# Graph attention with residual layer norm: two mask transpositions moved forward on the load queue, and the last batch's normaliser and applies dealt out anew

**Trace summary.** The page is one execution under the profiler, slowest core; times in us unless marked ns, Lnnn a source line. Parts: engine busy times, 40 slices in busy tenths (PEclk is TensorE's granted clock), DMA queues, the critical chain, the costliest instruction groups (busy, mean ns, idle before and its releaser), DMA issues.

```text
span 717.4 us, 18443 instructions
## 1 busy us (share of the span) xinstructions
PE 694.1 (97%) x5416; PEld 665.7 (93%) x5416; DVE 561.7 (78%) x1297; ACT 528.8 (74%) x1018; POOL 566.9 (79%) x702
## 2 busy tenths in 40 slices
PE   7799999999999999999999999999999999999795
PEld 6699999999999999999999999999999999999694
DVE  4697888778697887878778797887878788786664
ACT  5677787777777776877778778777868778776664
POOL 2656579697896979879797997979979697987971
PEclk9999999999999999999999999999999999999998
DMA  4985557669575685956668585686857659485622
GB/s 132 273 264 173 177 170 194 200 194 236 171 211 195 167 254 157 246 176 179 214 179 231 175 228 182 172 237 169 258 158 197 213 156 263 142 225 142 166 59 89
DMA packets 149729, 136.77 MB, mean 191 GB/s; under 512 B 84160, under 2 KB 133312, under 8 KB 149696
## 3 DMA queue, kind: packets, MB, share of 16 engines
q1 hardware_dynamic: 147968, 136.35, 66.2%
q10 hardware_dynamic: 1728, 0.01, 0.1%
HBM read 100.67 MB, written 16.78 MB: 164 GB/s over the span
## 4 chain that ended last, share of the span: by engine, by line
PE 91%; POOL 3%; DMA 2%; DVE 1%; issue 1%; ACT 0%; ACTq 0%; SPq 0%; POOLq 0%; DVEq 0%
PE ps_o L867 50%; PE ps_scores L845 27%; PE ps_sT L830 7%; PE ps_x L855 4%; PE ps_sT L831 3%; POOL y L441 1%; POOL bits L424 1%; DMA maskT<-bits 1%; DMA x_rows<-in_x_dram 1%; DMA a_cols<-in_L_gnn_a_rel_dram 0%; DVE ax_lo L666 0%; DVE xT_lo L663 0%; POOL x_hi L430 0%; POOL x_lo L432 0%; PE ps_o L875 0%
## 5 line engine op out<-in xcount | busy, mean ns | idle before, releaser
L867 PE MATMUL ps_o<-x_hi,pT_hi 128*128 128x258 f32 x1024 | 299.3, 292 | 5.1 <-POOL x_lo L432 5.1
L867 PE MATMUL ps_o<-x_hi,pT_lo 128*128 128x258 f32 x1024 | 290.5, 284 | 0.0
L867 PE MATMUL ps_o<-x_lo,pT_hi 128*128 128x258 f32 x1024 | 289.5, 283 | 0.0
L545 ACT ACTIVATE leaky<-ps_scores,steep_c 128x256 f32<-128x256 f32 (+2 forms) x192 | 111.7, 584 | 157.8 <-PE ps_scores L845 156.6
L424 POOL TENSOR_SCALAR bits<-adj_rows 128x1024 bf16<-128x1024 int32 x128 | 141.7, 1107 | 91.5 <-PE ps_sT L831 65.1
L867 PEld LDWEIGHTS ps_o<-x_hi,pT_hi 128*128 128x128 f32 x1024 | 194.5, 190 | 6.7 <-POOL x_lo L432 5.4
L867 PEld LDWEIGHTS ps_o<-x_lo,pT_hi 128*128 128x128 f32 x1024 | 195.0, 190 | 0.6
L867 PEld LDWEIGHTS ps_o<-x_hi,pT_lo 128*128 128x128 f32 x1024 | 194.1, 190 | 0.0
L657 DVE TENSOR_TENSOR pT_lo<-probs,pT_hi 128x1024 fp32r<-128x1024 f32 x128 | 174.8, 1366 | 18.2 <-ACT pT_hi L510 10.1
L510 ACT ACTIVATE pT_hi<-probs 128x1024 fp32r<-128x1024 f32 x128 | 134.6, 1052 | 11.2 <-PE ps_o L867 11.2
L845 PE MATMUL ps_scores<-xT_hi,ax_hi 128*128 128x384 f32 (+2 forms) x384 | 132.1, 344 | 7.4 <-DVE ax_lo L666 6.8
(11 more groups left out here) (84 smaller groups left out, 938.4 us busy)
## 6 DMA issues: line engine op xcount, KB each, us to landing
adj_rows<-in_adj_dram SPq DMA_DIRECT2D x128, 512.0 KB, 4.4
x_prep<-in_x_dram SPq DMA_DIRECT2D x64, 256.0 KB, 2.9
x_rows<-in_x_dram SPq DMA_DIRECT2D x64, 256.0 KB, 3.0
out_dram<-y SPq DMA_DIRECT2D x30, 512.0 KB, 3.3
maskT<-bits SPq DMA_TRANSPOSE x128, 3.1
out_dram<-y SPq DMA_DIRECT2D x1, 768.0 KB, 3.7
out_dram<-y SPq DMA_DIRECT2D x1, 256.0 KB, 3.4
a_cols<-in_L_gnn_a_rel_dram ACTq DMA_DIRECT2D x2, 2.5 KB, 2.9
```

The costliest lines, as they stand in the source:

```text
L545: act.activation(blocks_of_row(half, row, column, count), ps_scores[:, score_bank(n), 0:count * P].rearrange("p (c i) -> p c i", i=P), ACT ...
L867: last = pe.matmul(ps_o[:, q % 2, 0:DS], left[:, q % 2, a, :], right[:, half, a, :], start=(a == 0 and m == 0), stop=(a == TILES - 1 and m ...
```

**Timings so far.**

| | before |
|---|---|
| median of three runs | 722.49 us (721.73 to 722.66) |
| profiled execution, its own time | 719.49 us |
| its span | 717.4 us |
| TensorE matmul busy | 694.1 us (97%) |
| VectorE / ScalarE / GpSimd busy | 561.7 / 528.8 / 566.9 us |
| TensorE busy from 100 to 690 us | 584.87 us of 590 |
| share of the chain that ended last: TensorE / GpSimd / DMA / VectorE | 91 / 3 / 2 / 1% |
| last store (256 KB), issue to landing | 3.4 us |
| last-but-one store (768 KB), issue to landing | 3.7 us |
| the two last stores' issues on the sync queue | from 712.03 us, 1.40 us together |

**Reference program.**

```python
e_struct = einsum('bid,bjd,rd->bijr', x, x, a_rel)
e_time   = einsum('bijt,rt->bijr', cos(adj[..., None] * time_w), t_rel)
e        = leaky_relu(e_struct + e_time, negative_slope=0.2)
alpha    = softmax(where(1 <= adj <= 5, e[..., adj - 1], -9e15), axis=-1)
out      = layernorm(x + einsum('bij,bjd->bid', alpha, x), axis=-1)
```

**Change tried.** At the start, the sync queue issues the transpositions of the masks of tiles 0 and 1 in steps -4 and -3 instead of -3 and -2, and in each of these steps ahead of that step's adjacency load (tiles 3 and 4) instead of behind it. The x-preparation load of step -4 stays in front.

At the end, the normaliser of the last batch moves from VectorE to GpSimd, as in the earlier batches: two small tensor_scalar instructions (negative mean, variance) and one power per part in place of VectorE's 12. The apply becomes (y + negative mean) * rstd. GpSimd applies tiles 0 and 1, VectorE tiles 2 to 5, ahead of VectorE's handling of the attention output of tile 127 (`step(ALL + 1)`), and then tiles 6 and 7. ScalarE applies none. The two stores are the same, each behind its own part.

```diff
@@ sync
                 if q % 2 == 0 and present(q + LOADED, loop):
                     load_prep(q + LOADED, loop)
+                ahead = loop is None and q in (-TURNED - 1, -TURNED)
+                if ahead:
+                    turn_mask(q + TURNED + 1, loop)
                 if present(q + ADJ_LOADED, loop):
                     load_adj(q + ADJ_LOADED, loop)
-                if present(q + TURNED, loop):
+                if present(q + TURNED, loop) and not ahead and not (loop is None and q == 1 - TURNED):
                     turn_mask(q + TURNED, loop)
...
             for k, (first, last) in enumerate(LAST_PARTS):
-                sp.wait_ge(applied, ALL - TILES + sum(len(tiles) for tiles in POOL_APPLIES[:k + 1]))
-                sp.wait_ge(applied_by_act, sum(len(tiles) for tiles in ACT_APPLIES[:k + 1]))
+                sp.wait_ge(last_applied_by_pool, POOL_LAST)
+                sp.wait_ge(last_applied, last - POOL_LAST)
@@ gpsimd
+            def normaliser_of_last(part):
+                first, last = LAST_PARTS[part]
+                pool.wait_ge(y_ready, ALL - TILES + last)
+                pool.tensor_scalar(shift[:, 1, first:last], row_sums[:, TILES + first:TILES + last], -1.0 / D, None, ALU.mult).then_inc(last_mean_ready, 1)
+                pool.wait_ge(squared_ready, ALL - TILES + last)
+                pool.tensor_scalar(squared[:, 1, first:last], squared[:, 1, first:last], 1.0 / D ** 3, EPS, ALU.mult, ALU.add).then_inc(last_var_ready, 1)
+                pool.wait_ge(last_var_ready, part + 1)
+                pool.tensor_tensor(rstd[:, 1, first:last], squared[:, 1, first:last], minus_half[:, first:last], ALU.pow).then_inc(last_norm_ready, 1)
...
             steps(pool, step, -PREP, ALL)
-            step(ALL, None)
-            for c in POOL_APPLIES[0]:
-                apply_norm(ALL - TILES + c, None)
-            step(ALL + 1, None)
-            for c in POOL_APPLIES[1]:
-                apply_norm(ALL - TILES + c, None, part=1)
+            normaliser_of_last(0)
+            pool.wait_ge(last_mean_ready, 1)
+            pool.wait_ge(last_norm_ready, 1)
+            for c in range(POOL_LAST):
+                pool.tensor_scalar(y[:, 1, c, :], y[:, 1, c, :], shift[:, 1, c:c + 1], rstd[:, 1, c:c + 1], ALU.add, ALU.mult).then_inc(last_applied_by_pool, 1)
+            normaliser_of_last(1)
             check_batch(B - 1, None)
@@ scalar
             step(ALL + 2, None)
-            apply_last(0)
-            apply_last(1)
@@ vector
+            def apply_last(part):
+                first, last = LAST_PARTS[part]
+                dve.wait_ge(last_mean_ready, part + 1)
+                dve.wait_ge(last_norm_ready, part + 1)
+                for c in range(max(first, POOL_LAST), last):
+                    dve.tensor_scalar(y[:, 1, c, :], y[:, 1, c, :], shift[:, 1, c:c + 1], rstd[:, 1, c:c + 1], ALU.add, ALU.mult).then_inc(last_applied, 1)
...
             step(ALL, None)
-            normaliser_of_last(0)
+            apply_last(0)
             step(ALL + 1, None)
-            step(ALL + 2, None)
-            normaliser_of_last(1)
+            apply_last(1)
             find_suspects()
```

More of the change, by code:

```diff
@@ L89 @@
 LAST_PARTS = [(0, 6), (6, 8)]
-POOL_APPLIES = [(4, 5), (6,)]
-ACT_APPLIES = [(0, 1, 2, 3), (7,)]
+POOL_LAST = 2
 PAIR = 16
@@ L161, in relation_attention @@
         out_of_bounds = sb("out_of_bounds", [P, 2 * TILES + 1])
-        newton_last = sb("newton_last", [P, TILES])
         suspect = sb("suspect", [P, 2])
@@ L244, in relation_attention @@
         check_step = sem("check_step")
-        last_step = sem("last_step")
+        last_mean_ready = sem("last_mean_ready")
+        last_var_ready = sem("last_var_ready")
         norm_step = sem("norm_step")
@@ L249, in relation_attention @@
         applied = sem("applied")
-        applied_by_act = sem("applied_by_act")
+        last_applied = sem("last_applied")
+        last_applied_by_pool = sem("last_applied_by_pool")
         suspect_step = sem("suspect_step")
@@ L433, in split_x, with apply_norm @@
                                    ALU.subtract).then_inc(x_lo_ready, 1)
-            def apply_norm(g, loop, part=0):
+            def apply_norm(g, loop):
                 half, c = g // TILES % 2, g % TILES
[L437 to L440, removed]
+                until_all(pool, loop, (norm_ready, g // TILES + 1, 2))
                 pool.tensor_scalar(y[:, half, c, :], y[:, half, c, :], rstd[:, half, c:c + 1], shift[:, half, c:c + 1],
@@ L547, in steep_scores @@
                                    bias=steep_c[:, 0:1], scale=STEEP).then_inc(steep_ready, 1)
[L549 to L553, removed]
             def step(q, loop):
@@ L700, in add_x @@
                                          accum_out=row_sums[:, q % PAIR:q % PAIR + 1]).then_inc(y_ready, 1)
-            def normaliser_of_last(part):
+            def apply_last(part):
                 first, last = LAST_PARTS[part]
[L704 to L711, removed]
+                dve.wait_ge(last_mean_ready, part + 1)
+                dve.wait_ge(last_norm_ready, part + 1)
+                for c in range(max(first, POOL_LAST), last):
+                    dve.tensor_scalar(y[:, 1, c, :], y[:, 1, c, :], shift[:, 1, c:c + 1], rstd[:, 1, c:c + 1], ALU.add, ALU.mult).then_inc(last_applied, 1)
             def step(q, loop):
```

**Predicted.** TensorE carries 91% of the chain, so only the pipeline's filling and emptying can move. Start 1.0 us plus end 1.6 us make 2.6 us less: 719.9 us, range 718.4 to 721.3.

**After the run.** The edit hardly moved the run time (-0.34%).

| | before, timed beside it | after |
|---|---|---|
| median | 720.51 us (719.35 to 722.66, 8 runs) | 717.88 us (717.19 to 719.23, 8 runs) |
| profiled execution, its own time | 719.49 us | 717.91 us |
| its span | 717.4 us | 716.1 us |

The ratio after to before is 0.9966, with a 95% interval of 0.9951 to 0.998: faster by 0.34%, and the two medians are 2.63 us apart. The 8 runs of before include the three that the forecast started from (median 722.49 us); the other five have a median of 719.75 us, 1.87 us above the kernel after.

A forecast was written before the change was run, and what follows sets the result against it.

The forecast's parts named there:

- The start: Pipeline filling: VectorE's 1.99 us wait for the first mask goes, but ScalarE's pieces of x limit the gain to 1.0 us.
- The starting point: Whole kernel before the change: the forecast started from three runs with a median of 722.49 us.
- The delayed loads: Load queue at the start: adjacency and x rows pushed back by one transposition issue (1.35 us) have slack.
- The end: Pipeline emptying: normaliser on GpSimd brings the last apply to 711.5 and frees the last store; 1.6 us less.
- the power: GpSimd at the end: estimated 0.6 us for 2 columns; with variance and applies, last apply 1.5 us earlier.
- the earlier large store: Stores at the end: the large store leaves some 4 us earlier, so the last store no longer runs behind it.
- the last store setting the end: End of the kernel: the flag gains more, so the last store, landed about 716.3, sets the end.
- the two applies: VectorE at the end: two applies estimated at 0.6 us.
- the flag's path: End of the kernel: the flag gains about 2.1 us from 716.03, more than the last store.
- The strongest other way: Transpositions delay tiles 3 to 7, costing 1.5 us; power gain only 0.4 us: 723.6 us, no separate chance given.

**Why the prediction was right about the saving and wrong about the time.**

**The main cause of the measured outcome is the end.** With the new end alone the kernel took 718.10 us against 719.93 us of the kernel before on the same chip, 1.83 us of the 2.5 us that the whole change gave there (717.39 us). In the traces the time from the last sum of squares to the end of the span fell from 7.41 to 5.57 us. The start gave less: with the two masks moved forward alone the kernel was 0.2 and 0.4 us faster by the medians of two measurements (ratios 0.9984, interval 0.9969 to 0.9999, and 0.9986, interval 0.9976 to 0.9997). Added to the new end the move gave 0.7 us by the medians, but the intervals with and without it overlap.

**The starting point, wrong.** The forecast took 2.6 us from 722.49 us, the median of three runs, and gave 719.9 us with a range from 718.4 us. The change took 2.63 us by the medians (2.54 us on the chip where its parts were timed) and reached 717.88 us, below the range. What failed is the 722.49: the unchanged kernel has medians of 719.93 us (34 runs) and 720.36 us (23 runs) and single runs from 718.5 to 723.8 us. Its profiled execution, at 719.49 us, stood 2.2 us under the lowest of the three and was a sign of this that went unused. From 720.2 us, the median of all 69 runs of the unchanged kernel on those two chips, the same 2.6 us lead to 717.6 us. The range allowed for the sum's errors and hardly for this one. All three runs of the starting point lie over 721 us, where 22 of the 69 do; by that share this is a chance of about 1 in 30, and whether anything else raised them stays open. That the saving itself came out as 2.6 us is in part luck: the start was put at 1.0 us and gave 0.2 to 0.7, the end was put at 1.6 us and gave 1.83.

**The start, right in mechanism, but its size isn't a constant.** It was said that VectorE's 1.99 us wait for the first mask would go, and that only 1.0 us of it would count, because ScalarE is busy with pieces of x that VectorE needs next. Against the recorded trace that holds: the two score groups around the wait came 1.13 us closer, and VectorE then waited 0.65 us for ScalarE. What failed is that the 1.0 us was taken as there in every execution. Of three traces with the old load order only that one had the long wait. There the queue held the adjacency load in front of the transposition for 1.80 us; in the two others it held it for 0.47 us, the wait was 0.51 and 0.85 us, and the score groups were 4.72 and 4.74 us apart with the old order, against 4.71 to 4.73 us with the masks in front. So the move gives 1.1 us in some executions and nothing in others.

With the move alone, none of 24 runs was over 721 us; of the unchanged kernel, 22 of 69 were. That these high runs are those with the long hold is a guess, since they left no traces, and some numbers speak against it. The trace with the long hold is of a run of 719.49 us. The hold is worth 1.1 us, and the unchanged kernel's runs spread over 5.3 us. The 22 high runs had a mean granted clock of 0.990, the other 47 of 0.992, so a lower clock somewhere is a rival. And with the new end and the old order of the loads only one of 12 runs stood out (721.56 us, at a clock of 0.989, against a median of 718.10).

**The delayed loads, right.** The adjacency and x rows pushed back were said to have slack. Five traces with the move have no new wait on TensorE before 45 us.

**The stretch in between, not foreseen.** The sum had no term for it. In the first trace of the whole change the 0.76 us it was ahead went at 677 us: GpSimd's `x_hi`, on which TensorE waits to begin the last batch, took 1.10 us instead of 0.41, because VectorE's mask addition ran from 676.37 to 678.0 us, right over it. TensorE had then stood 5.82 us instead of 5.13, and its first 24 matmuls took 5.23 us at a mean granted clock of 0.55 instead of 4.64 us at 0.64 (full is 2.4 GHz; the matmuls at the low level, 1.2 GHz, are 0.42 us long, the others 0.28).

The cost is 1.3 us in this pair, and it falls on either order of the loads: five traces have it (a wait of 5.81 to 5.85 us, then 5.23 to 5.53 us for the matmuls), that of the new end alone among them, and three haven't (5.13 to 5.15 us, then 4.64 to 4.97), two of the unchanged kernel and the second of the whole change, whose span is 714.9 us instead of 716.1. Whether the move at the start makes it likelier stays open: four of five traces with the move have it, and one of three without, and the two traces of the move alone, both disturbed, have spans of 717.7 and 717.9 us against 717.4 and 716.6 of the unchanged kernel. So this loss may be what hides the start's gain in the medians. Without it the recorded pair, 1.3 us apart in span, would be 2.6 us apart, as the medians are; how often it falls in the runs without traces isn't known.

What decides it in the traces is when the mask's transposition, which releases the addition, lands. In the first trace of the whole change it landed while GpSimd made mask bits (`bits`), ahead of `x_hi`; in the second, 0.69 us behind the start of `x_hi`:

```profile
676.18 1.04 POOL L429 TENSOR_SCALAR bits<-adj_rows 128x1024 bf16<-128x1024 int32 x1
...
676.37 1.66 DVE L656 TENSOR_TENSOR probs<-leaky,maskT 128x768 f32<-128x768 f32 x1 [3.33 <-DMA maskT<-bits]
...
677.19 1.10 POOL L435 TENSOR_SCALAR x_hi<-x_rows 128x256 fp32r<-128x256 f32 x1
```

```profile
676.97 0.41 POOL L435 TENSOR_SCALAR x_hi<-x_rows 128x256 fp32r<-128x256 f32 x1
677.46 0.64 POOL L437 TENSOR_TENSOR x_lo<-x_rows,x_hi 128x256 fp32r<-128x256 f32 x1
...
677.66 1.25 DVE L656 TENSOR_TENSOR probs<-leaky,maskT 128x768 f32<-128x768 f32 x1 [4.85 <-DMA maskT<-bits]
```

In all eight traces the addition ends 0.81 us (0.80 in one) behind the end of the GpSimd instruction that was running when it began, however early it began. In the five disturbed ones `x_hi` starts 0.42 to 0.90 us behind the addition's start and ends 0.26 us behind its end. The Trainium skill, in "SBUF — State Buffer", section "SBUF: two separate sides", states that a VectorE instruction with two inputs in SBUF and a GpSimd instruction that reads SBUF exclude each other, and that the later one fully waits. The traces agree: the mask addition has two such inputs, it seems to wait for `bits` and then to hold up `x_hi`, though the 0.26 us left for `x_hi` are less than the 0.41 it takes alone. No run moved the addition by itself, so this cause is read from the timing and not shown by an experiment.

**The end, right in sum, with its terms mis-sized.** The forecast was 1.6 us, 1.5 of it by the power and 0.1 by the earlier large store, with the last store setting the end.
- From the last sum of squares to the last apply the change saved 3.02 - 1.92 = 1.10 us, not 1.5. Of the 0.4 us, 0.1 is the power on two columns (0.71 us, not 0.6), 0.14 the two applies (0.74 us, not 0.6), and the rest lies between the instructions, where one engine hands over to the next.
- The last store, no longer behind the large one, lands in 2.1 us instead of 3.4. This was worth 1.3 us to the store's path and had been put at 0.1. Against the last sum of squares the large store left 3.3 us earlier (1.24 us ahead of it instead of 2.04 behind); some 4 us had been forecast.
- Both together, 2.4 us, are more than the flag's path saved, 6.04 - 4.08 = 1.96 us (forecast 2.1). So the step that had the last store set the end failed: the flag sets it now, and 1.84 us came of it. In the kernel before the two were level: the store landed at 716.46 us, 0.9 us ahead of the end, the flag was ready at 716.03, 1.4 us ahead of it.
- With VectorE's applies of tiles 2 to 5 put back behind tile 127's output, the large store left 0.7 us behind the last sum of squares instead of 1.2 us ahead of it, the last store again took 3.2 us to land, and 0.67 us of the end's gain was lost in the trace, 0.63 us in the medians, where the intervals overlap. The power and GpSimd's earlier checks thus give about 1.2 us, and the early applies the other 0.7.

**The strongest other way, not met.** It had the load queue's new order cost 1.5 us and a power on two columns take as long as on eight. No such delay is in the traces with the move, and the power took 0.71 us on 2 columns, 1.36 on 6 and 1.67 on 8 where nothing disturbed it.

**What to carry to other kernels.**

Before a saving of a third of a per cent is taken off a median, look at how far the kernel varies by itself, and whether the wait that is to go has the same length in a second trace; here a wait on a DMA behind another in the same queue was 1.99 us in one trace and 0.51 and 0.85 us in two others, and taking it away moved the median by 0.2 to 0.4 us instead of 1.0. Where the end waits on two paths of the same length, such as a last store and a last check, a change pays only as far as it shortens both. Shorten the small work that feeds both first, and take large stores out of the last store's way, which here was worth 1.3 us to that store.

**What the runs showed that was not expected.**

- The same adjacency load, at the same place in the queue, was held for 0.47 us in two traces and for 1.80 us in a third. What held it isn't known.
- TensorE stands still for 5.1 to 5.9 us before the last batch in all eight traces, waiting for GpSimd's last split of x, and its clock is at the low level for most of the attention that follows (4.6 to 5.5 us instead of 2.9). That is 6.8 to 8.5 us that neither part of the change touches.
- Two executions of the same code differed by 1.2 us in span, 1.0 of it from whether one GpSimd instruction of 0.4 us met a VectorE instruction or not (0.7 us of waiting, 0.3 us in the matmuls behind).
